# The z tiles of attention go from VectorE to ScalarE, and the FFN's LayerNorm is issued in mid-tile

**Profiler page.** One profiled execution on the slowest core, in us unless ns is written; L12 is line 12 of the kernel. 1 busy time (PEld: TensorE's weight loads), 2 busy tenths in 40 slices (PEclk: granted clock), 3 DMA queues, 4 the chain that ended last, 5 costly groups with the idle time before them and its releaser, 6 DMA issues. The chain is left out here.

```text
span 4986.2 us, 65585 instructions; the slowest of 8 cores (4971.1 to 4986.2 us)
## 1 busy us (share of the span) xinstructions
PE 3648.4 (73%) x18452; PEld 1714.1 (34%) x18452; DVE 1831.5 (37%) x5360; ACT 1286.2 (26%) x2670; POOL 110.7 (2%) x210
## 2 busy tenths in 40 slices
PE   2588988888886965555725888898888969655557
PEld 1233434343442432222312334343434424322223
DVE  2335354554543111222323353645545431112223
ACT  5423242322322101111154232423223221011110
POOL 0000000000000010000000000000000000100000
PEclk8687878788886987777856878787888879877778
DMA  3111111101005453111031111011110054521111
GB/s 108 55 22 18 22 18 18 21 16 24 14 13 110 156 138 70 52 62 56 34 114 56 22 18 22 17 21 19 18 22 14 14 112 161 134 67 64 54 51 43
DMA packets 55537, 258.38 MB, mean 52 GB/s; under 512 B 13720, under 2 KB 13984, under 8 KB 34720
## 3 DMA queue, kind: packets, MB, share of 16 engines
q0 software_dynamic: 36464, 119.66, 12.0%
q1 hardware_dynamic: 15568, 111.47, 6.9%
q10 hardware_dynamic: 3168, 23.07, 1.3%
HBM read 273.15 MB, written 67.11 MB: 68 GB/s over the span
## 5 line engine op out<-in xcount | busy, mean ns | idle before, releaser
L851 ACT ACTIVATE prT<-dg,cstt 128x128 bf16<-128x128 f32 (+1 forms) x576 | 217.5, 388 | 1806.0 <-DVE dg L823 1370.9
L812 DVE TENSOR_SCALAR sp<-ps 128x512 f32<-128x512 f32 (+3 forms) x1104 | 631.9, 593 | 14.7 <-PE ps L805 4.9
L805 PE MATMUL ps<-QT,KT 128*128 128x512 bf16 (+3 forms) x1104 | 496.1, 490 | 182.2 <-DVE sp L812 143.2
L1105 PE MATMUL cb<-wf,cT 128*128 128x512 bf16 x2048 | 537.5, 427 | 91.9 <-DMA wf<-wf 80.8
L876 ACT ACTIVATE prT<-sp,cstt 128x128 bf16<-128x128 f32 (+2 forms) x1368 | 581.1, 490 | 17.8 <-DVE sp L812 11.7
L420 PE MATMUL bp<-wo,zTt 128*128 128x512 bf16 x2048 | 471.5, 394 | 89.8 <-DMA wo<-wo 72.2
L632 PE MATMUL pp<-xnT,wv 128*128 128x512 bf16 x2048 | 480.8, 398 | 0.1
L632 PE MATMUL pp<-xnT,wq 128*128 128x512 bf16 x2048 | 455.5, 383 | 0.0
L632 PE MATMUL pp<-xnT,wk 128*128 128x512 bf16 x2048 | 451.9, 381 | 0.0
L743 PE MATMUL pz<-va,prT 128*128 128x129 bf16 x3652 | 393.0, 266 | 27.3 <-ACT prT L876 12.0
L1105 PEld LDWEIGHTS cb<-wf,cT 128*128 128x128 bf16 x2048 | 216.6, 108 | 394.5 <-issue 214.8
(11 more groups left out here) (105 smaller groups left out, 2465.1 us busy)
## 6 DMA issues: line engine op xcount, KB each, us to landing
bx<-x SPq DMA_DIRECT2D x32, 1024.0 KB, 6.7
x2d<-b POOLq DMA_DIRECT2D x32, 1024.0 KB, 8.7
out<-co SPq DMA_DIRECT2D x32, 1024.0 KB, 4.7
c<-x2d SPq DMA_DIRECT2D x26, 1024.0 KB, 6.6
prT<-x ACTq DMA_DIRECT2D x16, 1024.0 KB, 5.0
prT<-x SPq DMA_DIRECT2D x16, 1024.0 KB, 5.0
wv<-wv POOLq DMA_DIRECT2D x32, 512.0 KB, 5.5
wq<-wq POOLq DMA_DIRECT2D x32, 512.0 KB, 5.4
```

The lines of the kernel that those rows point to most:

```text
L805: lambda e, c=c, q0=q0, n=n, bank=bank: e.matmul(psc[bank][:, 0:n], KT[:, c * 128:(c + 1) * 128], QT[:, q0 * 128: q0 * 128 + n], start=Tru ...
L812: lambda e, n=n, bank=bank, buf=buf: e.tensor_scalar(spanb[buf][:, 0:n], psc[bank][:, 0:n], 1024.0, -1024.0, ALU.min, ALU.max),
L851: soff=soff: e.activation(probsT[:, pslot:pslot + min(ncols, 128)], diagb[:, soff:soff + min(ncols, 128)] if ncols == 64 else diagb[:, 0:128],
L1105: lambda e, bi=bi, dc=dc, og=og, bk=bk: e.matmul(b["pb"][bk][:, :], b["xnT2"][bi][:, dc * 128:(dc + 1) * 128], b["wfT"][:, dc * D + og * 5 ...
```

**Old kernel.**

| what | value |
|---|---|
| time, median of two runs (lowest, highest) | 5169.86 us (4990.04, 5349.69) |
| the profiled execution's own time | 4987.77 us |
| span of its slowest core | 4986.2 us |
| busy: TensorE, VectorE, ScalarE | 73%, 37%, 26% of the span |
| VectorE's scaling of z (L757) | 512 of 351 ns |
| VectorE's copy of z's transpose (L773) | 512 of 215 ns |
| TensorE idle before the FFN's transposes (L939), until VectorE's cT (L947) | 384.1 us |

**Computes.**

```python
q = (ln(x) @ Wq.T).reshape(b, s, H, DH)          # k, v alike
scores = einsum('bqhd,bkhd->bhqk', q, k) / sqrt(DH)
scores = clip(scores, -1024, 1024) + alibi_causal_mask
z = einsum('bhqk,bkhd->bqhd', softmax(scores), v)
x = x + einsum('bqhd,ohd->bqo', z, Wo.reshape(d, H, DH))
n = ln(x)
gates = softmax(top_k(n @ gate_w.T + gate_b, 2))
x = x + n @ W.T + b + sum_of_2_experts(gates, (n @ A_e.T) @ B_e.T)
```

**Change tried.** The scaling of z and the copy of its transpose become ScalarE activations (Identity), with the semaphores changed to fit. In the FFN the load and the LayerNorm of a later tile move from the end of the tile (for tile i+3, load issued by SyncE) to a place before the first output matmuls (for tile i+2, from tile 1 on, load issued by ScalarE's queue).

```diff
-        first_w.append((s_dve, st["pz_guard"][qt % 2]))
-        first_w.append((s_dve, vaug_ready))
+        first_w.append((s_act, st["pz_guard"][qt % 2]))
+        first_w.append(vaug_ready)
...
-        zn = pg.op("vector",
-                   lambda e, zb=zb, qt=qt: e.tensor_scalar(
-                       ztm[zb][:, :], pz[qt % 2][:, 0:128],
-                       zcol[:, 4 + qt % 2:5 + qt % 2], None, ALU.mult),
-                   inc=s_dve,
+        zn = pg.op("scalar",
+                   lambda e, zb=zb, qt=qt: e.activation(
+                       ztm[zb][:, :], pz[qt % 2][:, 0:128], AF.Identity,
+                       scale=zcol[:, 4 + qt % 2:5 + qt % 2]),
+                   inc=s_act,
                    waits=[(s_dve, r), (s_pe, st["ztr_tok_pe"][zb])])
...
-            st["ptp_copy"] = pg.op(
-                "vector",
-                lambda e, h=h, qt=qt: e.tensor_copy(
+            st["ptp_copy"] = (s_act, pg.op(
+                "scalar",
+                lambda e, h=h, qt=qt: e.activation(
                     zT[:, h * SEQL + qt * 128: h * SEQL + (qt + 1) * 128],
-                    ptp[:, 0:128]),
-                inc=s_dve, waits=[(s_pe, zt)])
+                    ptp[:, 0:128], AF.Identity),
+                inc=s_act, waits=[(s_pe, zt)]))
...
@@ _plan_ffn, between the gate's operations and the output matmuls
+        ni = i + 2
+        if i >= 1 and ni < NT:
+            nb3 = ni % 3
+            ld = pg.op("scalar",
+                       lambda e, ni=ni, nb3=nb3: e.dma_start(
+                           b["x2b"][nb3][:, :], x2_d.ap()[ni]),
+                       inc=sem["cxl"][nb3], amt=16,
+                       waits=[(s_act, apply_tok[nb3]),
+                              (s_dve, ev_out[nb3]),
+                              (sem["dsb"][ni % 2], b_stores[ni])])
+            apply_tok[nb3] = _plan_ln(pg, b["x2b"][nb3], b["xnb"][nb3],
+                                      b["xnb"][nb3], b["cc"], 8 * nb3, sem,
+                                      (sem["cxl"][nb3], ld),
+                                      [(s_pe, xnb_rd[nb3])], eng="vector")
@@ _plan_ffn, at the end of a tile
-        ni = i + 3
-        if ni < NT:
-            nb3 = ni % 3
-            ld = pg.op("sync",
...
-            apply_tok[nb3] = _plan_ln(pg, b["x2b"][nb3], b["xnb"][nb3],
...
```

More of the change, by code:

```diff
@@ L282, in _build_seq @@
                       ptb_guard=[0, 0], probsT_guard=0, zc3_user=0,
-                      ptp_copy=0, ztr_tok_pe=[0, 0], pend_z=[])
+                      ptp_copy=(s_dve, 0), ztr_tok_pe=[0, 0], pend_z=[])
             pf32 = bufs["probsT"].bitcast(F32)
@@ L330, in emit_ln_tile @@
                         if j == 0:
-                            w = [(s_act, t8), (s_dve, st["ptp_copy"])]
+                            w = [(s_act, t8), st["ptp_copy"]]
                         tk = pg.op(
@@ L347, in emit_ln_tile @@
                                inc=s_dve, waits=[(s_pe, last_t)])
-                    st["ptp_copy"] = ct
+                    st["ptp_copy"] = (s_dve, ct)
                     cp_tok[i][g] = ct
@@ L698, in _plan_head @@
             if j == 0:
-                w = [(s_dve, v_ev[g4]), (s_dve, st["ptp_copy"])]
+                w = [(s_dve, v_ev[g4]), st["ptp_copy"]]
                 if g4 == 0:
@@ L709, in _plan_head @@
                 last_tr = tk
-        st["ptp_copy"] = pg.op(
+        st["ptp_copy"] = (s_dve, pg.op(
             "vector",
@@ L715, in _plan_head @@
                 ptp[:, 0:512]),
-            inc=s_dve, waits=[(s_pe, last_tr)])
+            inc=s_dve, waits=[(s_pe, last_tr)]))
     st["vts_tok"] = last_tr
@@ L768, in emit_z @@
                        inc=s_pe,
-                       waits=[(s_dve, zn), (s_dve, st["ptp_copy"])])
+                       waits=[(s_act, zn), st["ptp_copy"]])
             st["ztr_tok_pe"][zb] = zt
-            st["ptp_copy"] = pg.op(
-                "vector",
-                lambda e, h=h, qt=qt: e.tensor_copy(
+            st["ptp_copy"] = (s_act, pg.op(
+                "scalar",
+                lambda e, h=h, qt=qt: e.activation(
                     zT[:, h * SEQL + qt * 128: h * SEQL + (qt + 1) * 128],
-                    ptp[:, 0:128]),
-                inc=s_dve, waits=[(s_pe, zt)])
+                    ptp[:, 0:128], AF.Identity),
+                inc=s_act, waits=[(s_pe, zt)]))
         flush_z()
@@ L1184, in _plan_ffn @@
                               waits=[(s_dve, t_) for t_ in ev4])
-        ni = i + 3
-        if ni < NT:
-            nb3 = ni % 3
-            ld = pg.op("sync",
[L1189 to L1194, removed]
-            apply_tok[nb3] = _plan_ln(pg, b["x2b"][nb3], b["xnb"][nb3],
-                                      b["xnb"][nb3], b["cc"], 8 * nb3, sem,
-                                      (sem["cxl"][nb3], ld),
-                                      [(s_pe, xnb_rd[nb3])], eng="vector")
 def _host_consts():
```

**Effect.** The kernel now needs 3.4% less time.

The changed kernel takes 0.9657 of the time before, with a 95% interval of 0.9625 to 0.9689. Its profiled execution took 4830.87 us, where that of the kernel before took 4987.77 us, 156.9 us more. The medians over all runs (4836.28 and 5030.44 us) hold executions in which a die ran at a lower clock, so the ratio, which leaves those out, and the profiled executions are what is compared here.

The account below looks back on a forecast made before the run. The prediction took TensorE to be held up by in-order engines in the FFN and in attention. From 4990 us it took 130 for the FFN and 50 for attention, giving 4810 us, range 4690 to 4910.

Parts of the forecast that it names:

- The FFN term: FFN, last stage: issuing the load and LayerNorm earlier saves 5 us for each of 26 tiles, 130 us.
- the old stall: FFN tile's edge: TensorE idles 15.74 us before its transposes; 1 us of that was to stay.
- the new stall: FFN mid-tile: VectorE, blocked by the moved statistics, copies late; about 11.7 us come back, counted as 9.7.
- the load would land 2 us sooner: FFN: the moved load lands about 2 us earlier, since no store of the output runs beside it.
- The attention term: Attention, both sequences: z tiles on ScalarE relieve VectorE, for a net gain of 50 us.
- The cost in the first six heads: Attention, first six heads: ScalarE has many small Exps, so its new work costs perhaps 58 us.
- the 0.3 us for each z tile: Attention, first six heads: cost assumed for each of 192 z tiles, giving 58 us.
- the gain of the later heads: Attention, later heads: VectorE sets the pace there, so relieving it brings some 110 us back.
- The way to the other side: Attention: ScalarE sets the pace everywhere, 410 us more, giving 5270 us; slower by over 2% had chance 0.07.

**Why the prediction was right in its total, and wrong in one term.**

**The main cause.** The changed kernel is 3.4% faster (ratio 0.9657) mainly because VectorE no longer stands blocked between two tiles of the FFN. With the FFN's move alone the ratio was 0.9699; with the z tiles' move alone it was 0.9965. VectorE takes its instructions in order, and the LayerNorm's tiny operations at the end of a tile waited there for a load and two passes of ScalarE, ahead of the copies that TensorE needed for the next tile. TensorE's wait there was 384.1 us and is 27.8 us now. The same LayerNorm in mid-tile holds back another copy, and TensorE's wait for that rose from 20.4 to 232.7 us. The net is 144 us. With those tiny operations put on GpSimd the second wait fell back to 20.6 us and the kernel took 4596.2 us, against 4830.87 for the changed kernel: the blocked engine was all of that wait.

The Trainium skill ("TensorE: Matmul & The Clock Gate", section "Architectural detail: the array is 16× 32×32, not 1× 128×128") says that ScalarE's and VectorE's queues are strictly first in, first out. The trace agrees: in one tile of the changed kernel the copy of the gate's weights (L1138) starts at 2210.75, 0.13 us after the start of the last tiny operation (L594), though the transpose that it copies (L1134) had started at 2202.22 and took 0.27 us.

**The FFN term, predicted at 130 us, was right.** It said that the stall at the tile's edge goes and that a part of it comes back in mid-tile. With the FFN's move alone the profiled execution was 141.5 us shorter. The prediction let 1 us of the old stall stay per tile, and 27.8 us over 32 tiles is 0.9 us. It put the new stall at 9.7 us; the mean, (232.7 - 20.4) / 26, is 8.2. It guessed that the load would land 2 us sooner without a store beside it, and the median fell from 6.6 to 4.8 us. The old stall was a little over-estimated: it was taken from one tile with 15.7 us, of which 14.7 were to go, where the mean of what went is 356.3 / 26 = 13.7. The two errors nearly cancel: 5.5 us per tile instead of 5.

**The attention term, predicted at 50 us, was mis-sized.** The z tiles' move alone brought 17 us (ratio 0.9965). The cost in the first six heads, put at 58 us for both sequences, came out: 29.3 us in one. That is in part luck, since the 0.3 us for each z tile behind it was read from no row. The step that failed is the gain of the later heads, put at some 110 us: it measured 35.6 us in a sequence, 71 in two. That the late heads would give 110 us was taken from TensorE's waits in a window that also held four early heads, and the new work on ScalarE in the late heads was put at nothing. TensorE's waits in the late heads of one sequence on core 1, before and after:

```profile
PE ps L805 <- DVE sp L812: 60.0, 117, 1.0
...
PE ptp L766 <- DVE zTt L773: 23.4, 42, 1.2
```

```profile
PE ptp L766 <- ACT zTt L773: 36.4, 79, 1.3
PE ps L805 <- DVE sp L812: 26.3, 43, 1.3
```

The waits there were 83.4 us to begin with, and 62.7 us remain, because part moved to ScalarE. These 20.7 us are not all of the 35.6. The two windows, before and after (window, length, busy us of TensorE, weight loads, VectorE, ScalarE and GpSimd with their instructions, mean granted clock, DMA share, GB/s):

```profile
710.40:1534.00 823.60, 699.92 (x3743) 335.60 (x3741) 439.26 (x1171) 263.58 (x517) 12.65 (x24) 0.83 0.10 17
```

```profile
739.60:1527.60 788.00, 681.50 (x3742) 325.34 (x3741) 374.57 (x859) 323.03 (x829) 12.66 (x24) 0.87 0.10 18
```

TensorE was busy 18.4 us less with the same matmuls, at a higher mean granted clock (0.87 against 0.83); no run isolates what that gave. VectorE gave up 64.7 us there and ScalarE took on 59.5. The timeline of a late head on core 1 after the change shows ScalarE without a gap (a bracket would tell of idle time), and TensorE waiting for its copy:

```profile
1171.32 0.26 ACT L773 ACTIVATE zTt<-ptp 128x128 bf16<-128x128 bf16 x1
...
1171.57 0.40 ACT L851 ACTIVATE prT<-dg,cstt 128x128 bf16<-128x128 f32 x1
...
1171.72 0.27 PE L766 MATMUL ptp<-idbt,zt 128*128 128x128 bf16 x1 [0.35 <-ACT zTt L773]
1171.88 0.60 ACT L865 ACTIVATE prT<-sp,cstt 128x384 bf16<-128x384 f32 x1
1172.38 1.32 ACT L876 ACTIVATE prT<-sp,cstt 128x512 bf16<-128x512 f32 x2
1173.61 0.34 ACT L757 ACTIVATE zt<-pz,zc 128x128 bf16<-128x128 f32 x1
```

In this row of scores, with two full spans and a part, ScalarE has become the one that sets the pace.

That the total came within 21 us of the 4810 predicted is in part luck too: the FFN's move gave 11.5 us more than its term, and the z tiles 33 us less.

**Why the early heads lose.** In heads 0 to 5 of one sequence on core 1 the wait before z's transpose more than doubled, before and after:

```profile
PE ptp L766 <- DVE zTt L773: 30.0, 63, 1.1
```

```profile
PE ptp L766 <- ACT zTt L773: 67.3, 74, 3.4
```

The Exps of heads 0 and 1 are cut into 64 columns, eight for one row of head 1. In the timeline of head 1 on core 1 after the change the reciprocal is done at 313.72, and z's scaling starts only at 316.50, behind Exps that the program put before it:

```profile
313.56 0.16 DVE L752 RECIPROCAL zc<-pz 128x1 f32<-128x1 f32 x1
...
315.06 1.52 ACT L876 ACTIVATE prT<-sp,cstt 128x64 bf16<-128x64 f32 x6
...
316.50 0.35 ACT L757 ACTIVATE zt<-pz,zc 128x128 bf16<-128x128 f32 x1
...
317.15 0.26 PE L766 MATMUL ptp<-idbt,zt 128*128 128x128 bf16 x1 [3.16 <-ACT zTt L773]
```

Heads 0 and 1 lost about 14 us of the 29.3; heads 2 to 5, whose Exps are cut into 128 columns, lost the rest. With only the late heads' z tiles on ScalarE, and the FFN as before, the kernel took 4918.95 and 4933.39 us, 55 us or more under the runs of the kernel before beside it, where moving all of them gave 17 us.

**The way to the other side** that the prediction named, ScalarE setting attention's pace everywhere and 410 us more, did not come: the cost stayed in six heads of sixteen, and in the other ten, where TensorE had waited for VectorE, the move gave 35.6 us in a sequence.

**What to carry to other kernels.**

An in-order engine that has to wait for a load is blocked for everybody behind it, so ask of each tiny operation what stands behind it in its engine's program, and put a chain that waits for a load on an engine that owes nobody anything at that time; here that was worth more (4596.2 against 4830.87 us) than moving the chain to a place where it holds back less. Issue a load from a queue that is free early, even if it then lands more slowly: issued by SyncE, 8.2 us ahead of the gate's Exp and landing in 7.8 us instead of 4.8, it made the kernel 130.3 us faster. Before work is moved from a busy engine to a less busy one, count both engines' work for each stage: the same move gave 35.6 us in ten heads of a sequence and took 29.3 in the other six.

**What the runs showed of the hardware.**

TensorE's mean granted clock rose as the stalls went. The windows of the FFN of the first sequence on core 2 from 1850 us to its end (in the order of numbers given above for the late heads), in the changed kernel:

```profile
1850.00:2416.00 566.00, 381.99 (x1935) 171.86 (x1935) 155.28 (x603) 88.72 (x108) 0.00 (x0) 0.78 0.21 65
```

and with the tiny operations on GpSimd:

```profile
1850.00:2300.00 450.00, 362.89 (x1935) 167.59 (x1935) 145.16 (x538) 88.47 (x108) 13.84 (x65) 0.86 0.26 83
```

The same 1935 matmuls are busy 19.1 us less, which over two sequences is 38 us. The run with GpSimd gained 234.7 us over the changed kernel, where the stall accounts for 212.1; I take the difference, 22.6 us, to be part of this, which no run isolates. A higher mean clock does not always go with less busy time: in the kernel before, the same stretch had a clock of 0.75 and TensorE was busy 377.06 us, less than the 381.99 of the changed kernel at 0.78. In one tile of the changed kernel, after 8.78 us of idle, the pair of small matmuls with the gate's weights (L1142) took 0.76 us; after 0.64 us of idle, with the tiny operations on GpSimd, it took 0.46.

GpSimd took a little longer for a 128x1 operation, 0.27 us for the last of the chain (L594) against 0.21 us on VectorE, and that cost nothing, since TensorE did not wait for it. The Trainium skill ("Perfetto Trace Analysis", section "Optimizing Scalar/DVE Operations") warns that moving work from VectorE to GpSimd may not help, since they share a read port of SBUF. Here it did, with a ratio of 0.9200 against 0.9657, because VectorE, busy 33% of the changed kernel's span, had not been short of throughput: it had stood blocked.
